# Graph stage of a one-core megakernel: adjacency product first, weight product second, no transposes

### Which function is being tuned?

```python
def _L1_gnn_ref(x, adj, Wg0, bg0, Wg1, bg1, Wih, Whh, bih, bhh):
    h = jax.nn.relu(jnp.einsum('ts,bsh->bth', adj, x @ Wg0 + bg0))
    h = jax.nn.relu(jnp.einsum('ts,bsh->bth', adj, h @ Wg1 + bg1))
    ...  # LSTM over windows of 1 to 4 nodes, written back into h
    return h

x = x + _L0_gnn_ref(_layernorm(x, axis=-1), ...)
x = x + _L0_ffn_ref(_layernorm(x, axis=-1), ...)
x = x + _L1_gnn_ref(_layernorm(x, axis=-1), adj, L1_gnn_Wg0, L1_gnn_bg0, ...)
x = x + _L1_ffn_ref(_layernorm(x, axis=-1), ...)
```

### What was edited?

Both layers are regrouped as (adj x) W in place of adj (x W). The normalised group, nodes on the partitions, is itself the stationary operand of the product by `adjT`, so no transpose is needed; the products by `adjT` and `wg0` and the one by `adjT` in layer 2 are four 128-column products each, and the one by `wg1` holds the weight stationary and takes all 512 columns at once. The biases become tiles computed once at the head of the stage: `bias0` is adj times the rows of `bg0`; its negative, `under0`, is used in `max(z, -bias0)`, which is `relu(z + bias0) - bias0`; the missing `bias0` is carried through layer 2 into the tile `bias1`. The two evictions with a bias on VectorE are now a maximum with `under0`, and an add of `bias1` into `Y`; ScalarE makes two plain copies out of PSUM and one relu on `Y` in place, from SBUF to SBUF. The pipeline is four turns deep in place of five, and every product has a pair of banks.

```diff
@@ -1144,25 +1144,28 @@
         bias_g = take(4 * SKIPS)
         take = carve()
         xn = take(2, W)
-        xnT = take(2, W)
+        m1 = take(2, W)
         v1 = take(2, W)
-        h1T = take(2, W)
-        v2 = take(2, W)
+        m2 = take(2, W)
+        under0 = take(D)
+        bias0 = take(D)
+        carried = take(P)
+        bias1 = take(P)
 
 
         with nc.Block() as block:
             xn_ready = steps("g_xn_ready", 2)
-            t_done = steps("g_t_done", 2)
-            xnT_ready = steps("g_xnT_ready", 2)
+            m1_done = steps("g_m1_done", 2)
+            m1_ready = steps("g_m1_ready", 2)
             v1_done = steps("g_v1_done", 2)
             v1_ready = steps("g_v1_ready", 2)
-            m1_done = steps("g_m1_done", 2)
-            h1_ready = steps("g_h1_ready", 2)
+            m2_done = steps("g_m2_done", 2)
+            m2_ready = steps("g_m2_ready", 2)
             v2_done = steps("g_v2_done", 2)
-            v2_ready = steps("g_v2_ready", 2)
-            m2_done = steps("g_m2_done", 2)
-            h2_ready = steps("g_h2_ready", 2)
-            psT, psV1, psM1, psV2, psM2 = banks[0:2], banks[2], banks[3], banks[4], banks[5]
+            sum_ready = steps("g_sum_ready", 2)
+            bias0_done, carried_done, bias1_done = sem("g_bias0_done"), sem("g_carried_done"), sem("g_bias1_done")
+            bias0_ready, carried_ready = sem("g_bias0_ready"), sem("g_carried_ready")
+            psM1, psV1, psM2, psV2 = banks[0:2], banks[2:4], banks[4:6], banks[6:8]
 
             @block.sync
             def _(sp):
@@ -1170,84 +1173,107 @@
 
             @block.vector
             def _(dve):
-                for s in (xn_ready, v1_ready, v2_ready):
+                for s in (xn_ready, v1_ready, sum_ready):
                     s.open(dve)
 
-                def biased(dst, src, row):
-                    return nc.vector.tensor_tensor(dst.rearrange("p (a b) -> p a b", b=D),
-                                                   src.rearrange("p (a b) -> p a b", b=D),
-                                                   row.unsqueeze(1).broadcast_to([P, NB, D]), ALU.add)
+                def by_batch(t):
+                    return t.rearrange("p (a b) -> p a b", b=D)
+
+                def every_batch(tile):
+                    return tile.unsqueeze(1).broadcast_to([P, NB, D])
+
+                def norm(g, v):
+                    dve.wait_ge(m1_done.sem, m1_done.done(g - 2))
+                    normalise(xn[:, v, :], g).then_inc(xn_ready.sem, 1)
+
+                dve.wait_ge(bias0_done, 1)
+                nc.vector.tensor_copy(bias0, psV2[0][:, 0:D]).then_inc(bias0_ready, 1)
+                link(nc.vector.tensor_scalar(under0, psV2[0][:, 0:D], -1.0, None, ALU.mult))
+                dve.wait_ge(carried_done, 1)
+                nc.vector.tensor_copy(carried, psV2[1][:, 0:P]).then_inc(carried_ready, 1)
+                dve.wait_ge(bias1_done, 1)
+                link(nc.vector.tensor_copy(bias1, psV2[0][:, P:2 * P]))
+
+                def body(t):
+                    if t.has(2):
+                        g, v = t.group(2)
+                        dve.wait_ge(v1_done.sem, v1_done.done(g))
+                        dve.wait_ge(m2_done.sem, m2_done.done(g - 2))
+                        nc.vector.tensor_tensor(by_batch(v1[:, v, :]), by_batch(psV1[v][:, :]), every_batch(under0),
+                                                ALU.max).then_inc(v1_ready.sem, 1)
+                    if t.has(0):
+                        g, v = t.group(0)
+                        dve.wait_ge(v2_done.sem, v2_done.done(g))
+                        nc.vector.tensor_tensor(by_batch(Y[:, cols(g)]), by_batch(psV2[v][:, :]), every_batch(bias1),
+                                                ALU.add).then_inc(sum_ready.sem, 1)
+                    if t.has(4):
+                        norm(*t.group(4))
+
+                over_groups(dve, body, ahead=4)
+                dve.wait_ge(s_lstm, 16)
+                nc.vector.tensor_tensor(bias_g, bih, bhh, ALU.add)
+
+            @block.scalar
+            def _(act):
+                for s in (m1_ready, m2_ready):
+                    s.open(act)
 
                 def body(t):
                     if t.has(1):
                         g, v = t.group(1)
-                        dve.wait_ge(v2_done.sem, v2_done.done(g))
-                        dve.wait_ge(m2_done.sem, m2_done.done(g - 2))
-                        biased(v2[:, v, :], psV2[:, :], cst("bg1")).then_inc(v2_ready.sem, 1)
+                        act.wait_ge(m2_done.sem, m2_done.done(g))
+                        act.wait_ge(v2_done.sem, v2_done.done(g - 2))
+                        nc.scalar.copy(m2[:, v, :], psM2[v][:, :]).then_inc(m2_ready.sem, 1)
                     if t.has(3):
                         g, v = t.group(3)
-                        dve.wait_ge(v1_done.sem, v1_done.done(g))
-                        dve.wait_ge(m1_done.sem, m1_done.done(g - 2))
-                        biased(v1[:, v, :], psV1[:, :], cst("bg0")).then_inc(v1_ready.sem, 1)
-                    if t.has(5):
-                        g, v = t.group(5)
-                        dve.wait_ge(t_done.sem, t_done.done(g - 2))
-                        normalise(xn[:, v, :], g).then_inc(xn_ready.sem, 1)
-
-                over_groups(dve, body, ahead=5)
-                dve.wait_ge(s_lstm, 16)
-                nc.vector.tensor_tensor(bias_g, bih, bhh, ALU.add)
-
-            @block.scalar
-            def _(act):
-                for s in (xnT_ready, h1_ready, h2_ready):
-                    s.open(act)
+                        act.wait_ge(m1_done.sem, m1_done.done(g))
+                        act.wait_ge(v1_done.sem, v1_done.done(g - 2))
+                        nc.scalar.copy(m1[:, v, :], psM1[v][:, :]).then_inc(m1_ready.sem, 1)
+                    if t.has(0):
+                        g, v = t.group(0)
+                        act.wait_ge(sum_ready.sem, sum_ready.done(g))
+                        nc.scalar.activation(Y[:, cols(g)], Y[:, cols(g)], ACT.Relu)
+
+                over_groups(act, body, ahead=4)
+
+            @block.tensor
+            def _(pe):
+                for s in (m1_done, v1_done, m2_done, v2_done):
+                    s.open(pe)
+                nc.tensor.matmul(psV2[0][:, 0:D], cst("adjT"), cst("bg0"), start=True, stop=True).then_inc(bias0_done, 1)
+                pe.wait_ge(bias0_ready, 1)
+                nc.tensor.matmul(psV2[1][:, 0:P], bias0, cst("adjT"), start=True, stop=True).then_inc(carried_done, 1)
+                pe.wait_ge(carried_ready, 1)
+                nc.tensor.matmul(psV2[0][:, P:2 * P], cst("wg1"), carried, start=True, stop=False)
+                nc.tensor.matmul(psV2[0][:, P:2 * P], cst("bg1"), cst("adjT"), start=False, stop=True)\
+                    .then_inc(bias1_done, 1)
+
+                def four(g, v, dst, src, rhs, src_ready, bank_used, done):
+
+                    pe.wait_ge(src_ready.sem, src_ready.done(g))
+                    pe.wait_ge(bank_used.sem, bank_used.done(g - 2))
+                    for b in range(NB):
+                        last = nc.tensor.matmul(dst[v][:, b * P:(b + 1) * P], src[:, v, b * P:(b + 1) * P], rhs,
+                                                start=True, stop=True)
+                    last.then_inc(done.sem, 1)
+
+                def whole(g, v):
+                    pe.wait_ge(m2_ready.sem, m2_ready.done(g))
+                    pe.wait_ge(sum_ready.sem, sum_ready.done(g - 2))
+                    nc.tensor.matmul(psV2[v][:, :], cst("wg1"), m2[:, v, :], start=True, stop=True)\
+                        .then_inc(v2_done.sem, 1)
 
                 def body(t):
                     if t.has(0):
-                        g, v = t.group(0)
-                        act.wait_ge(m2_done.sem, m2_done.done(g))
-                        nc.scalar.activation(Y[:, cols(g)], psM2[:, :], ACT.Relu).then_inc(h2_ready.sem, 1)
+                        whole(*t.group(0))
+                    if t.has(1):
+                        four(*t.group(1), psM2, v1, cst("adjT"), v1_ready, m2_ready, m2_done)
                     if t.has(2):
-                        g, v = t.group(2)
-                        act.wait_ge(m1_done.sem, m1_done.done(g))
-                        act.wait_ge(v2_done.sem, v2_done.done(g - 2))
-                        nc.scalar.activation(h1T[:, v, :], psM1[:, :], ACT.Relu).then_inc(h1_ready.sem, 1)
-                    if t.has(4):
-                        g, v = t.group(4)
-                        act.wait_ge(t_done.sem, t_done.done(g))
-                        act.wait_ge(v1_done.sem, v1_done.done(g - 2))
-                        nc.scalar.copy(xnT[:, v, :], psT[v][:, :]).then_inc(xnT_ready.sem, 1)
-
-                over_groups(act, body, ahead=5)
-
-            @block.tensor
-            def _(pe):
-                for s in (t_done, v1_done, m1_done, v2_done, m2_done):
-                    s.open(pe)
-
```

(52 more changed lines are left out.)

### What does the profiler show before the change?

One profiled execution on the slowest core, in us unless ns is written; L12 is line 12 of the kernel. 1 busy time (PEld: TensorE's weight loads), 2 busy tenths in 40 slices (PEclk: granted clock), 3 DMA queues, 4 the chain that ended last, 5 costly groups with the idle time before them and its releaser, 6 DMA issues. The chain is left out here.

```text
span 2847.5 us, 52537 instructions
## 1 busy us (share of the span) xinstructions
PE 2368.5 (83%) x13188; PEld 1954.8 (69%) x13188; DVE 2164.7 (76%) x5293; ACT 1700.3 (60%) x2826; POOL 612.7 (22%) x600
## 2 busy tenths in 40 slices
PE   3997986999999999789898996827777799999950
PEld 3995953888888889567797773315565577777740
DVE  7666965778788865777787889776665699999969
ACT  1551333888888734778787873403333488888840
POOL 0000000000000000000000002217777456666640
PEclk7997997999999999999999995858888899999975
DMA  3000000910000000000000001001111122222239
GB/s 138 0 0 0 0 18 21 226 28 0 0 0 0 0 30 0 0 0 0 1 0 1 0 1 38 29 13 52 50 49 50 45 79 80 78 81 81 77 89 313
DMA packets 135205, 118.83 MB, mean 42 GB/s; under 512 B 13040, under 2 KB 119664, under 8 KB 133872
## 3 DMA queue, kind: packets, MB, share of 16 engines
q1 hardware_dynamic: 113136, 73.60, 10.1%
q0 software_dynamic: 17408, 36.21, 3.8%
q10 hardware_dynamic: 4608, 8.39, 0.8%
HBM read 54.12 MB, written 64.03 MB: 41 GB/s over the span
## 5 line engine op out<-in xcount | busy, mean ns | idle before, releaser
L251 PE MATMUL bank<-t 128*128 128x512 f32 (+1 forms) x2008 | 833.3, 415 | 82.4 <-DVE t L1410 70.7
L252 PE MATMUL bank<-t 128*128 128x512 f32 (+1 forms) x2008 | 784.0, 390 | 0.0
L253 PE MATMUL bank<-t 128*128 128x512 f32 (+1 forms) x2008 | 783.1, 390 | 0.0
L251 PEld LDWEIGHTS bank<-t 128*128 128x128 f32 x2008 | 391.9, 195 | 191.8 <-issue 67.8
L253 PEld LDWEIGHTS bank<-t 128*128 128x128 f32 x2008 | 390.2, 194 | 77.2
L252 PEld LDWEIGHTS bank<-t 128*128 128x128 f32 x2008 | 392.3, 195 | 54.5
L1377 ACT ACTIVATE t<-bank,t 128x512 f32<-128x512 f32 (+1 forms) x504 | 295.3, 640 | 89.2 <-PE bank L253 66.0
L1979 POOL DMA_INDIRECT outs_scratch<-t x288 | 297.1, 1031 | 212.2 <-DMA outs_scratch<-t 103.2
L1744 POOL DMA_INDIRECT rows_scratch<-t x256 | 263.9, 1031 | 188.0 <-DVE t L1781 107.2
L2099 ACT ACTIVATE t<-bank,t 128x512 f32<-128x512 f32 x288 | 197.7, 686 | 45.0 <-PE bank L253 44.6
L1134 POOL COPY t<-t 128x24 f32 x32 | 20.4, 639 | 912.8 <-PEq L77 488.9
(11 more groups left out here) (240 smaller groups left out, 4120.9 us busy)
## 6 DMA issues: line engine op xcount, KB each, us to landing
rows_scratch<-fill SPq DMA_DIRECT2D x72, 264.0 KB, 6.1
t<-rows_scratch SPq DMA_DIRECT2D x72, 264.0 KB, 2.9
t<-outs_scratch SPq DMA_DIRECT2D x64, 256.0 KB, 4.2
X<-xT_dram SPq DMA_DIRECT2D x8, 1024.0 KB, 14.0
out_dram<-X ACTq DMA_DIRECT2D x32, 256.0 KB, 3.9
t<-ffn_dram SPq DMA_DIRECT2D x9, 512.0 KB, 3.5
outs_scratch<-t POOLq DMA_INDIRECT x288, 2.3
rows_scratch<-t POOLq DMA_INDIRECT x256, 2.3
```

What stands on the lines that cost most here:

```text
L251: nc.tensor.matmul(dst, w_low, x_high, start=start, stop=False)
L252: nc.tensor.matmul(dst, w_high, x_low, start=False, stop=False)
L253: return nc.tensor.matmul(dst, w_high, x_high, start=False, stop=stop)
```

### How long did it take before?

| what | value |
|---|---|
| time, median of 3 runs | 2840.57 us (2839.74 to 2842.16) |
| span of the profiled execution | 2847.5 us |
| TensorE busy over the span | 2368.5 us (83%) |
| VectorE busy | 2164.7 us (76%) |
| ScalarE busy | 1700.3 us (60%) |
| graph stage, 1010 to 1130 us: TensorE busy | 120 of 120 us, granted clock 1.00 |
| graph stage, 1010 to 1130 us: VectorE busy | 71.5 of 120 us |
| graph stage, 1010 to 1130 us: ScalarE busy | 52.8 of 120 us |

### Faster or slower?

About level: a run takes 0.43% less time than it did.

The changed kernel took 2829.95 us (median of 5 runs, 2826.97 to 2833.23) against 2842.10 us (median of 5 runs, 2839.74 to 2843.22): a ratio of 0.9957, with a 95% interval of 0.9945 to 0.9969. That is 12.2 us less, between about 9 and 16. The profiled execution spans 2825.2 us, 22.3 us less than that of the kernel before; of this, 9.5 us lie in the graph stage, 3.8 us in front of it and 9.0 us behind it, where the code is the same in both.

A forecast was written before the change was run, and what follows sets the result against it. TensorE was taken as the limit in the graph stage; 13.2 us saved in steady groups, less 1.1 at the head and 0.7 at the end, gave 11.4 us less: 2829 us, between 2824 and 2834.

The forecast's parts named there:

- main term: Graph stage: without transposes the group period falls 0.44 us to 3.57, about 13.2 us less over about 30 steady groups.
- gapless at 4.01 us per group: Graph stage: TensorE never idles, with 0.44 us for four transposes and 3.57 us for 32 passes of 128 columns.
- VectorE and ScalarE kept waiting for TensorE within each turn: Graph stage: VectorE's 2.7 us and ScalarE's about 1.8 us of work per group do not set the pace.
- the one product taken 512 columns wide: Fourth product of each group: two passes of 512 columns take 0.90 us, no gain over eight short ones.
- the chain that makes the bias tiles: Head of graph stage: four small products and three VectorE copies before the first normalisation cost about 2.9 us, an estimate.
- The saving set against it: First group of graph stage: no transposes or their eviction, 1.8 us saved before its first product, leaving 1.1 us lost net.
- The extra add at the end: End of graph stage: an add of 0.69 us stands before the last relu, counted as 0.7 us lost.

### Why was the prediction right in its main term and its total, and where its terms were off?

The main cause of the result is that TensorE, busy in every moment of the graph stage between its head and its end, no longer does four transposes per group of four batches. They held it for 0.43 to 0.44 us in each of 32 groups. With four transposes per group put back into the changed kernel, on TensorE alone, a group took 3.97 us in place of 3.54 and the time rose from 2829.95 to 2843.68 us, level with the kernel before (ratio 1.0000, 0.9990 to 1.0011). With the transposes and their eviction by ScalarE left out of the kernel before, and its order of products, single banks and bias evictions kept, a group took 3.57 us in place of 4.01 and the time was 2829.20 us, that of the changed kernel.

The prediction said that TensorE is gapless at 4.01 us per group and would be gapless at 3.57. It was: the period is 3.54 us, and TensorE was busy for 90 of 90 us between 1010 and 1100 us. VectorE and ScalarE kept waiting for TensorE within each turn, as foreseen.

It said that the one product taken 512 columns wide costs what four of 128 columns do. That held too: 0.86 against 0.89 us, and with the product cut in four the timed runs could not be told from the changed kernel (2829.15 us). The small difference is why a group gains 0.47 us and not 0.44.

It took 2.9 us for the chain that makes the bias tiles. This term was too small: the chain holds the first normalisation for 4.32 us. Its first product begins 1.44 us behind the last layer-norm operation, 0.33 later than the first normalisation did before. Its first two steps are hops of 1.15 and 1.26 us: a pair of passes at the low clock (0.77 and 0.80 us), a vector copy of 0.29 us, and 0.03 to 0.11 us each way between the engines. The third, with two products, takes 1.58 us. The saving set against it, 1.8 us because the first group has no transposes and no eviction of them ahead of its first product, was 1.79; but 0.68 us of it, TensorE's wait for ScalarE's first eviction, came back behind the first product. So the head of the stage lost 2.53 us and not 1.1. With the chain left out the stage was 3.8 us shorter. The extra add at the end was put at 0.69 us: from the start of TensorE's last product to the end of the last relu it took 1.79 us and takes 2.52, so 0.73.

A term was missing: TensorE's clock at the start. The granted clock is 0.50 (1.2 GHz) when the stage begins. Before, it rose to 1.00 (2.4 GHz) 7.4 us into the stage, in both profiles of that kernel; after the change 13.0 and 14.4 us into it, in the two profiles. The stage is counted here from the last layer-norm operation ahead of it to the first operation of the LSTM stage. From the first product of a group on, TensorE worked 3.3 us at the low clock before and 5.8 us after, leaving out its wait for the first eviction; at half rate the difference is worth 1.2 us. The two profiles of the changed kernel agree with such a price: with a rise 1.3 us later the stage was 0.60 us longer.

With these terms the stage adds up, in us (less time is negative):

| term | predicted | measured |
|---|---|---|
| transposes and wide pass, from the first product on | -13.2 | -14.6 |
| transposes and eviction ahead of the first product | -1.8 | -1.8 |
| chain that makes the bias tiles | +2.9 | +4.3 |
| add ahead of the last relu | +0.7 | +0.7 |
| low clock from the first product on | none | +1.2 |
| wait for the first eviction, now behind the first product | none | +0.7 |
| sum | -11.4 | -9.5 |

The measured -14.6 is an estimate from the rates, 31 groups times 0.44 us and 32 times 0.03, where the prediction counted about 30 groups at 0.44; the +1.2 is an estimate too, as said above. The other measured terms are read from the first profile of each kernel. The stage itself was 9.53 us shorter (9.0 between the second profiles). So the mechanism held, but that the forecast of 2829 us came within 1 us of the measured 2829.95 was in part luck: the saving was set too low, the chain too low as well, two costs were not foreseen, and the timed gain came out larger than that of the stage.

The Trainium skill ("TensorE: Matmul & The Clock Gate", Part 1) says that the number of slow matmuls at a start differs from run to run of the same kernel. The traces agree for the changed kernel, with 13.0 and 14.4 us; the kernel before gave 7.4 both times. The same page (Part 4, PE-mode transpose) says that the full clock does not engage for transposes. Here the measurement decides against it: with four transposes in every 36 passes of TensorE the granted clock was 1.00 from 1010 to 1130 us of the kernel before, and each of the four cost 0.11 us like the passes around it. Nor did the clock come up sooner once they were gone: with the transposes left out of the kernel before it rose 10.9 us into the stage in place of 7.4.

The timed gain, 12.2 us (9 to 16), is above the stage's 9.0 to 9.5 and just inside its interval. Two differences stay open. The stages with the same code scatter by 4 us in front and by 12 us behind, so single profiles cannot say whether 3 us of the gain lie outside. And the kernel with transposes put back has a graph stage 5.1 us longer than the kernel before. About as much is in its bias chain (4.3 us), its extra add (0.7) and a later clock, less what the wide pass saves; yet its time is the same within 3 us. Among the timed executions with a mean granted clock of 0.917 or more the 5 us do appear, 2844.20 us (median of 5) against 2839.35 (median of 6); among those at 0.912 or less they do not, 2842.27 (5) against 2845.11 (11). What offsets them there was not found.

### What carries over to other kernels?

Where TensorE has no idle time in a stage, count its passes per tile: a regrouping that lets the data serve as stationary operand in the layout it already has removes a transpose at full price (here 0.43 to 0.44 us for four), and other merits of the rewrite were worth next to nothing here (the wider product 0.03 us a group, the pairs of banks nothing that shows). Look at what such a rewrite puts at the head of a stage: a chain of tiny dependent products and copies cost 1.15 to 1.58 us a step at the low clock, and without it TensorE's clock came up 9.6 us into the stage in place of 13.0 and 14.4. One term measured by putting the work back, and by leaving it out of the old kernel, settles more than the difference of two spans.

### What did the runs show of the hardware?

The granted clock did not follow from how soon TensorE began to work. In the kernel before it began 2.28 us into the stage and the clock was up 5.1 us later; in the changed one it began 1.44 us into the stage, with four small products and idle time of 0.4 to 1.5 us between them, and the clock was up 11.6 us later (12.9 in the second profile). Without the bias chain it took 6.9 us, and in the kernel before without its transposes 8.6 us. Counted from the end of the last idle gap of the head the rise came after 3.3 us in the kernel before (3.4 in its second profile), after 3.7 and 5.0 us in the changed one, and after 5.8 us in the kernel before without its transposes; no run here isolated what sets the moment.

At the full clock a product of f32 data by 128 columns is two passes of 0.111 us, each with its own weight load, and a pass of 512 columns takes 0.43 us, or 0.108 us for each 128 columns: loading the stationary operand every 128 columns was all but free. With the wide product cut into four, each with its own load, a group took 0.03 us more.
